# Expert biases of two experts as two 64-row products, issued ahead of both experts' other products

**Profiler page.** The page is one execution under the profiler, slowest core; times in us unless marked ns, Lnnn a source line. Parts: engine busy times, 40 slices in busy tenths (PEclk is TensorE's granted clock), DMA queues, the critical chain, the costliest instruction groups (busy, mean ns, idle before and its releaser), DMA issues.

```text
span 859.1 us, 10532 instructions
## 1 busy us (share of the span) xinstructions
PE 747.7 (87%) x4094; PEld 349.2 (41%) x4094; DVE 584.7 (68%) x1014; ACT 417.9 (49%) x573; POOL 6.3 (1%) x18
## 2 busy tenths in 40 slices
PE   0137999999998899999777899999978999999996
PEld 0112444444443345544543345333224444444442
DVE  5899998999764367754776776667758544554344
ACT  4999999999953121311101344544731322222222
POOL 0200000000000000000000000000000000000000
PEclk9867999999999999999869899999989999999999
DMA  9953342344302211308012800000440000000000
GB/s 295 244 147 95 94 126 74 84 136 111 98 1 103 95 51 51 76 16 136 1 26 67 185 1 2 2 2 1 148 148 1 1 13 13 13 13 1 13 13 24
DMA packets 24576, 58.47 MB, mean 68 GB/s; under 512 B 4416, under 2 KB 11904, under 8 KB 22128
## 3 DMA queue, kind: packets, MB, share of 16 engines
q1 hardware_dynamic: 23952, 54.78, 23.1%
q0 software_dynamic: 576, 3.03, 1.3%
HBM read 52.26 MB, written 5.54 MB: 67 GB/s over the span
## 4 chain that ended last, share of the span: by engine, by line
PE 76%; DVE 13%; ACT 4%; DMA 3%; issue 3%; SPq 1%; DVEq 0%; ACTq 0%
PE psum L1248 47%; PE psum L1426 7%; PE psum L1389 4%; PE psum L1508 3%; PE psum L1353 3%; DVE arena L1067 3%; DVE arena L861 3%; PE psum L1493 2%; PE psum L1239 2%; DMA arena<-in_lora 2%; PE psum L1410 2%; ACT arena L629 2%; PE psum L1390 1%; PE psum L1468 1%; PE psum L1271 1%
## 5 line engine op out<-in xcount | busy, mean ns | idle before, releaser
L1248 PE MATMUL psum<-arena 128*128 128x512 f16 (+3 forms) x2096 | 410.7, 355 | 11.8 <-DVE arena L895 6.0
L1248 PEld LDWEIGHTS psum<-arena 128*128 128x128 f16 x2096 | 189.6, 98 | 230.0 <-DVE arena L895 6.9
L629 ACT ACTIVATE arena<-arena 128x1024 f32<-128x1024 f32 x174 | 171.2, 1070 | 6.8 <-DVE arena L879 6.7
L1067 DVE TENSOR_REDUCE arena<-psum 128x1 f32<-128x512 f32 (+3 forms) x176 | 108.5, 639 | 47.7 <-PE psum L1390 45.9
L782 ACT ACTIVATE arena<-psum 128x1024 f32<-128x1024 f32 x80 | 80.5, 1024 | 66.8 <-PE psum L1495 34.1
L1223 DVE TENSOR_TENSOR arena<-arena 128x512 f32<-128x512 f32 x56 | 38.7, 691 | 86.3 <-ACT arena L810 86.0
L615 ACT ACTIVATE arena<-psum 128x512 f16<-128x512 f32 (+1 forms) x74 | 39.3, 561 | 107.7 <-PE psum L1353 53.1
L810 ACT ACTIVATE arena<-psum,arena 128x512 f32<-128x512 f32 x64 | 43.7, 686 | 93.0 <-PE psum L1248 90.2
L1389 PE MATMUL psum<-arena 80*128 80x128 f16 (+3 forms) x256 | 73.3, 326 | 10.0 <-DVE arena L1067 7.7
L861 DVE SCALAR_TENSOR_TENSOR arena<-psum,arena 128x512 f16<-128x512 f32 (+1 forms) x74 | 45.7, 643 | 45.6 <-ACT arena L615 45.6
L615 ACT ACTIVATE arena<-arena 128x512 f16<-128x512 f32 (+5 forms) x65 | 56.7, 917 | 33.0 <-DVE arena L995 15.6
(11 more groups left out here) (96 smaller groups left out, 621.4 us busy)
## 6 DMA issues: line engine op xcount, KB each, us to landing
arena<-in_w_e SPq DMA_DIRECT2D x8, 1024.0 KB, 4.8
arena<-in_codes_gu SPq DMA_DIRECT2D x14, 512.0 KB, 6.7
arena<-in_codes_attn SPq DMA_DIRECT2D x8, 512.0 KB, 11.5
arena<-in_x SPq DMA_DIRECT2D x4, 1024.0 KB, 8.2
arena<-q_half SPq DMA_DIRECT2D x32, 128.0 KB, 4.2
arena<-in_scales_gu SPq DMA_DIRECT2D x14, 256.0 KB
arena<-in_codes_down SPq DMA_DIRECT2D x7, 512.0 KB, 6.2
arena<-in_scales_down SPq DMA_DIRECT2D x14, 256.0 KB
```

Source lines behind the costliest of these rows:

```text
L629: nc.scalar.activation(WB[n % 8], WB[n % 8], ACT.Prelu, bias=bias, scale=scale, alpha=slope).then_inc(S("line"), 1)
L1067: V.tensor_reduce(MX[:, tt, h:h + g], ring_max.at(key)[:, 0:g * w].rearrange("p (g w) -> p g w", g=g), AX_X, ALU.max).then_inc(ring_max.fr ...
L1248: ins = mm(dst, l, r, start=(i == 0), stop=(i == len(pairs) - 1))
```

**Starting point.**

| | before |
|---|---|
| time, median of 3 runs | 862.0 us (861.45 to 862.22) |
| profiled execution: its own time / span of the core | 861.33 us / 859.1 us |
| granted TensorE clock, mean over the span | 0.954 |
| TensorE matmuls (PE) busy | 747.7 us (87%), 4094 instructions |
| VectorE (DVE) busy | 584.7 us (68%), 1014 instructions |
| ScalarE (ACT) busy | 417.9 us (49%), 573 instructions |
| TensorE weight loads (PEld) busy | 349.2 us (41%), 4094 instructions |
| L1248 (all matmuls of the helper `product`) | 2096 matmuls, 410.7 us busy |

**Computes.**

```python
def _L1_ffn_ref(x, W_gate, b_gate, W_e, b_e):
    logits = x @ W_gate + b_gate
    _, top_idx = jax.lax.top_k(logits, 2)
    y_all = jax.nn.relu(jnp.einsum('bsd,edh->bseh', x, W_e) + b_e)
    y = jnp.take_along_axis(y_all, top_idx[..., None], axis=2)
    return y.mean(axis=2)
...
x = x + _layernorm(_L1_ffn_ref(_layernorm(x, axis=-1), L1_ffn_W_gate, L1_ffn_b_gate, L1_ffn_W_e, L1_ffn_b_e), axis=-1)
```

**Modification.** BE now has half as many columns and uses both halves of the partitions: rows 0 and 32 hold the even experts' biases (high and low), rows 64 and 96 the odd experts'. ONES has ones in all four of these rows. Before the twelve matmuls of an even expert, two matmuls of 64 rows each write the biases of this expert and of the next one, one from partitions 0 to 63 and one from 64 to 127, into the two experts' PSUM banks; the twelve matmuls of each expert then only accumulate. The odd expert's bank is waited for at that point, ahead of the even expert's products. BE is one piece of 2048 columns in place of two, with a second VectorE instruction for the low half in rows 96 to 127.

```diff
-        BE = at(o, NE * D, F16)
+        BE = at(o, NE // 2 * D, F16)
...
-                  ("be0", I["b_e"][:, 0:2048], 2048, BE[:, 0:2048]), ("be1", I["b_e"][:, 2048:4096], 2048, BE[:, 2048:4096])]
+                  ("be", I["b_e"], NE // 2 * D, BE)]
...
-        piece_at = {0: [4], 1: [5, 6], 2: [7], 3: [8], 4: [9], 5: [10]}
+        piece_at = {0: [4], 1: [5, 6], 2: [7], 3: [8], 4: [9]}
...
                 else:
+                    if name == "be":
+                        low(dst[96:128, :], stage(i)[0][96:128, 0:n], WSCALE, dst[96:128, :], S("be_low"))
                     low(dst[32:64, :], stage(i)[0][32:64, 0:n], WSCALE, dst[32:64, :], S("piece"))
...
             ring_max.wait_all_free(pe)
+            pe.wait_ge(S("be_low"), 1)
...
                     key = ("e", e, t)
-                    ring_tail.wait_free(pe, key)
-                    product(ring_tail.at(key), [halves(XT, k, slice(P * t, P * t + P)) for k in range(KC)],
-                            [halves(EW[e], k, slice(0, D)) for k in range(KC)],
-                            [(ONES, BE[:, D * e:D * e + D])]).then_inc(ring_tail.full(key), 1)
+                    if e % 2 == 0:
+                        c = D * (e // 2)
+                        for half in range(2):
+                            r = slice(64 * half, 64 * half + 64)
+                            ring_tail.wait_free(pe, ("e", e + half, t))
+                            mm(ring_tail.at(("e", e + half, t)), ONES[r, :], BE[r, c:c + D], start=True, stop=False)
+                    pairs = [(l[a], r[b]) for l, r in zip([halves(XT, k, slice(P * t, P * t + P)) for k in range(KC)],
+                                                          [halves(EW[e], k, slice(0, D)) for k in range(KC)])
+                             for a, b in ((0, 0), (0, 1), (1, 0))]
+                    for i, (l, r) in enumerate(pairs):
+                        ins = mm(ring_tail.at(key), l, r, start=False, stop=(i == len(pairs) - 1))
+                    ins.then_inc(ring_tail.full(key), 1)
...
+    def pair_rows(b):
+
+        t = np.zeros((P, b.shape[0] // 2 * b.shape[1]), np.float32)
+        t[0] = t[32] = b[0::2].reshape(-1)
+        t[64] = t[96] = b[1::2].reshape(-1)
+        return t
...
-    ones_rows[[0, 32]] = 1.0
+    ones_rows[[0, 32, 64, 96]] = 1.0
...
-        "b_e": bias_rows(a["L1_ffn_b_e"][:, perm].reshape(-1)),
+        "b_e": pair_rows(a["L1_ffn_b_e"][:, perm]),
```

**Estimate beforehand.** TensorE was taken to bound the last stage: 7.0 us saved by pairing gives 855.0 us, a fully exposed changeover of 2.9 us gives 857.9. Expecting about a third of that, it forecast 856.0 us, range 854.2 to 861.0.

**Effect.** Change in run time: +0.42%.

| | before | after |
|---|---|---|
| median of 5 runs | 862.0 us (861.14 to 863.1) | 865.38 us (864.53 to 866.4) |
| ratio, 95% interval | | 1.0042 (1.0027 to 1.0057) |
| profiled execution / span | 861.33 / 859.1 us | 866.38 / 864.2 us |
| PE busy | 747.7 us, 4094 matmuls | 751.1 us, 4094 matmuls |
| DVE busy | 584.7 us | 584.5 us |

The change made the kernel 3.4 us slower. The first question is where. LBW holds the low-rank weights of the down-projection loop.

A forecast was written before the change was run, and what follows sets the result against it.

The forecast's parts named there:

- a gain forecast for the last stage: Last stage: pairing the bias matmuls was to save 7.0 us, less about a third of the changeover cost, leaving 6 us.
- Loading the biases as one piece ... which I count as nothing: Earlier loop: one ScalarE copy fewer and no VectorE work removed, counted as no change in time.
- The changeover between 128-row and 64-row products: Last stage: array layout change at each pair, 0.09 us, 2.9 us if fully exposed; about a third of that expected.
- the 7.0 forecast: Last stage: one slot of 0.2175 us saved for each of 32 pairs, 7.0 us, before any changeover cost.
- the two halves stream at once: Last stage: a pair's two matmuls on different row halves overlap, saving one slot per pair, 7.0 us over 32 pairs.
- eight of them in turn: Evidence for overlap, from strip products: eight took 1.06 us, where one after another they would take 1.74 us.
- the last stage is bound by TensorE: Last stage: products run without a gap and relu waits 88.1 us for TensorE, so a matmul removed saves its time.
- asking for the odd expert's bank one product earlier brings no wait: Last stage: the bank was emptied several products before, so the earlier request adds no new wait.
- The strongest way to the slower side: Last stage: halves do not overlap and every pair pays the changeover, 2.9 us, ending at 864.9; slower side's chance 0.07.

**Why the prediction was wrong.**

**The main cause.** The forecast was 856.0 us and the kernel took 865.38, 9.4 us more: some 6 us are a gain forecast for the last stage that did not come, and 3.4 us a loss in an earlier loop that was not forecast. The kernel became 3.4 us slower because the biases, now one piece, are split by two VectorE instructions in the same step of the down-projection loop. Each takes 2.28 us; before, they stood in two different steps. The small operation that TensorE waits for stands behind both, so TensorE's wait in that step grew from 0.35 to 2.67 us, and in the profiled execution its granted clock then fell to 0.50 and the following 26 matmuls took 6.72 us instead of 5.61. In that execution the loop lost 3.5 us, about 1.8 by the wait and 1.7 by the half clock; how the two share the loss in an average execution stays open. With the second split alone moved to the next step the kernel took 862.85 us, which can't be told from the 861.87 of before; with the new load alone and the old last stage it took 865.24 us, all of the loss.

- **"Loading the biases as one piece ... which I count as nothing" is the step that failed and made the kernel slower.** The sum of VectorE's work is indeed unchanged (584.7 and 584.5 us), but the forecast added it up over the loop. What counts is the step: both splits came in front of one operation on the path, in a step that already ended on that operation. The other step, freed of its split, gave back about 0.5 us of the 2.3 (the step without the drop of clock can be seen with the new load and the old last stage: 14.65 us from one step's 26 matmuls to the next, against 15.19).
- **The changeover between 128-row and 64-row products was sized at 0.09 us per pair, and a third of that expected; it measured 0.2 us.** This is the step that failed in the last stage. The forecast read the price at one edge only, from 32-column products of the attention stage (they start 0.15 us after the matmul ahead of them, an ordinary successor 0.06), and expected most of it to be hidden. Nothing of it was hidden, and it was paid at both edges: 0.31 us into the pair and 0.32 out of it, against the ordinary pace of 0.216. So each pair gained one slot of streaming and paid about as much at its edges, 32 x 0.2 = 6.4 us of the 7.0 forecast, and the last stage was left where it was: 25.77 us from tile to tile, 25.78 before. The Trainium skill, "TensorE: Matmul & The Clock Gate", Part 3 ("The mechanism"), says that a weight load overlaps with matmuls in flight only when their row groups differ; the same section also lets a load into a background weight buffer go ahead. At the edges this trace agrees with the first: a 64-row load behind a 128-row matmul starts at 780.01, with its own matmul. Between 128-row matmuls, which use the same rows, it does not: there the load starts about 0.2 us ahead of its matmul, and in a block of two pairs the second pair's loads are done while the first pair's matmuls run. It is the measurement that decides: here loads went ahead where the split of the rows stayed the same, and not where it changed. That the late load is the whole price of an edge fits its 0.10 us, but is not shown separately.
- **That the two halves stream at once was right.** A second pair behind the first added 0.22 us for two products. The forecast took it from 32-column products that run four at a time, and put eight of them in turn at 1.74 us by the pace of fp16 products. These are fp32, and the second four start 0.45 us behind the first four, so eight in turn would be nearer 8 x 0.45 = 3.6 us (an estimate), and the overlap that it read was larger still. With the changeovers halved, by putting four biases down together, the kernel took 859.61 us, 3.2 us less than with pairs. The Trainium skill, "TensorE: Matmul & The Clock Gate", Part 3 ("Measured speedup vs the span model"), gives a few nanoseconds per further tile; that fits the 0.39 us that the two matmuls of a pair take together, but its sum has no term for the edges, which decided here.
- **That the last stage is bound by TensorE was right.** ScalarE's relu waited 92.2 us for products after the change and 88.1 before, and the 3.4 us taken out of TensorE's stream by halving the changeovers came off the time almost whole.
- **That asking for the odd expert's bank one product earlier brings no wait was right.** The stretch from product to product shows no gap besides the two edges, and asking for four banks at once brought none either.
- **The strongest way to the slower side, that the halves run one after the other, was not what happened.** The kernel did end on that side, at 865.4 us against the 864.9 named for it, but by another path.

**What to carry to other kernels.**

When two pieces of side work are merged into one, look at the step into which the merged work falls and at what stands behind it on the same engine; the engine's total says nothing about it, and two 2.3 us operations that left TensorE waiting 0.35 us in each of two steps cost 3.4 us more in one. A product on half of the rows pays only when several pairs stand together: price both edges of a block from the distance between starts (here 0.1 us each), set them against the slot saved (0.22 us), and make the blocks few. A change of several parts is best split by part, since here one part lost 3.4 us and the other, grouped by four and with the split moved, took 2.3 us off the kernel before (859.61 against 861.87; interval 0.5 to 4.1).

**What the runs showed of the hardware that was not expected.**

- A weight load did not run ahead across a change between 128-row and 64-row products, in either direction: it started with its matmul, and the step was 0.09 to 0.10 us longer. Between products of one kind, 128-row or 64-row, it ran about 0.2 us ahead and cost nothing.
- A VectorE operation over 32 partitions takes as long as over 128. The groups by shape of the kernel after, busy and mean ns:

```profile
L861 DVE SCALAR_TENSOR_TENSOR arena<-arena 128x2048 f16<-128x2048 f32 x11 | 25.2, 2292 | 5.5 <-ACT arena L615 5.2
L861 DVE SCALAR_TENSOR_TENSOR arena<-arena 32x2048 f16<-32x2048 f32 x2 | 4.6, 2284 | 0.1
```

  Using more partitions with fewer columns therefore saves nothing when the rows must be split by separate instructions: two over 32 partitions and 2048 columns cost the same 4.6 us as before.
- The same wait of 2.7 us was followed by half clock in one execution and by full clock in another (0.50 and 1.00 in the 2 us behind it). It cost its own time in one and about 1.7 us more in the other.
